# Carrying the four own blocks of the transposed probabilities by transfers in the inner head groups

## The diff under test

In the inner iterations all 16 (q, k) pairs of the probabilities go by transfers, the first eight from SP and the last eight from ScalarE's queue. The four VectorE transposes of the own blocks are gone, with their semaphore and TensorE's wait for it. The values keep their twelve transfers and four own transposes. The first and the last iteration of each half are as before.

```diff
-FROM_SP = 7
+PROBS_MOVED = QUADS * QUADS * 16
+FROM_SP = 8
...
-        probs_own = sem("probs_own")
...
+        all_quads = [(q, k) for q in range(QUADS) for k in range(QUADS)]
         pairs_of_quads = [(q, k) for q in range(QUADS) for k in range(QUADS) if q != k]
...
                 sp.wait_ge(probs_blocked, moves(m, s))
-                for q, k in pairs_of_quads[:FROM_SP]:
+                for q, k in all_quads[:FROM_SP]:
                     sp.dma_start(prob_block(k, q), from_quad(0, q, k)).then_inc(probs_moved, 16)
...
                 act.wait_ge(probs_blocked, moves(m, s))
-                for q, k in pairs_of_quads[FROM_SP:]:
+                for q, k in all_quads[FROM_SP:]:
                     act.dma_start(prob_block(k, q), from_quad(0, q, k)).then_inc(probs_moved, 16)
...
-            def turn_own_probs(n):
-                dve.wait_ge(attn_done, n)
-                for q in range(QUADS):
-                    done = nc.vector.transpose(prob_block(q, q), own_block(soft_v, q))
-                done.then_inc(probs_own, 1)
...
-                    dve.wait_ge(probs_moved, moves(HALVES * INNER - 1, TICKS - 1) * MOVED)
+                    dve.wait_ge(probs_moved, moves(HALVES * INNER - 1, TICKS - 1) * PROBS_MOVED)
...
                     if inner:
                         turn_probs(tick0 + s)
-                        if not outputs:
-                            turn_own_probs(tick0 + s)
...
                     if outputs and inner:
                         add_output(done_half, done_it, done_g, 1)
-                        turn_own_probs(tick0 + s)
...
                     if inner:
-                        pe.wait_ge(probs_own, moves(m, s))
-                        pe.wait_ge(probs_moved, moves(m, s) * MOVED)
+                        pe.wait_ge(probs_moved, moves(m, s) * PROBS_MOVED)
```

## The program it belongs to

```python
q = (layernorm(x) @ Wq).reshape(32, 64, 32, 128).transpose(0, 2, 1, 3)
k = (ctx @ Wk).reshape(32, 64, 8, 128).transpose(0, 2, 1, 3)
v = (ctx @ Wv).reshape(32, 64, 8, 128).transpose(0, 2, 1, 3)
q = q * cos + rotate_half(q) * sin
k = k * cos + rotate_half(k) * sin
k, v = jnp.repeat(k, 4, axis=1), jnp.repeat(v, 4, axis=1)
scores = jnp.einsum('bhqd,bhkd->bhqk', q, k) / sqrt(128)
attn = softmax(where(mask == 0, -1e9, scores))
x = x + tanh(g_xattn) * (einsum('bhqk,bhkd->bhqd', attn, v) merged over heads @ Wo)
z = (layernorm(x) @ A_w.T).reshape(..., 64, 8)      # 64 experts of rank 8
out = (z * gate[..., None]).reshape(..., 512) @ B_w.T * 2.0   # gate: softmax of the top 16 experts
x = x + tanh(g_ffn) * out
```

## Baseline

| | |
|---|---|
| median of 3 runs | 1201.81 us (1199.35 to 1202.39) |
| profiled execution | 1202.24 us, span 1200.3 us |
| TensorE matmul busy | 1174.3 us, 98% of the span |
| VectorE busy | 892.8 us, 74% |
| ScalarE busy | 434.8 us, 36% |
| GpSimd busy | 468.1 us, 39% |
| chain that ended last | PE 89%, DVE 4%, POOL 2%, the rest 1% each or less |
| granted TensorE clock | 1.0 over the whole span |

### One profiled run, no edit

One profiled execution on the slowest core, in us unless ns is written; L12 is line 12 of the kernel. 1 busy time (PEld: TensorE's weight loads), 2 busy tenths in 40 slices (PEclk: granted clock), 3 DMA queues, 4 the chain that ended last, 5 costly groups with the idle time before them and its releaser, 6 DMA issues.

```text
span 1200.3 us, 22283 instructions
## 1 busy us (share of the span) xinstructions
PE 1174.3 (98%) x7668; PEld 956.8 (80%) x7668; DVE 892.8 (74%) x1693; ACT 434.8 (36%) x688; POOL 468.1 (39%) x278
## 2 busy tenths in 40 slices
PE   5999999999999999999999999999999999999998
PEld 4788888888888888877888888888888888878887
DVE  7878777777777787668777787777777777776653
ACT  4543324343333434344433434342334334431110
POOL 5552435344343434366343434242535344520000
PEclk9999999999999999999999999999999999999999
DMA  7421222222222222132112222222222222110001
GB/s 247 156 63 33 73 55 56 71 55 53 68 54 69 54 53 57 58 101 88 43 42 70 55 53 57 50 68 54 72 55 55 56 68 52 38 49 18 36 35 53
DMA packets 155867, 76.29 MB, mean 64 GB/s; under 512 B 139056, under 2 KB 139184, under 8 KB 155696
## 3 DMA queue, kind: packets, MB, share of 16 engines
q1 hardware_dynamic: 120032, 69.07, 20.0%
q10 hardware_dynamic: 35024, 4.54, 2.2%
q0 software_dynamic: 768, 2.10, 0.5%
HBM read 55.92 MB, written 4.19 MB: 50 GB/s over the span
## 4 chain that ended last, share of the span: by engine, by line
PE 89%; DVE 4%; POOL 2%; issue 1%; SPq 1%; ACT 1%; DMA 1%; DVEq 0%; ACTq 0%
PE proj_ps L1165 16%; PE proj_ps L1167 14%; PE proj_ps L1166 14%; PE y_ps L1165 10%; PE y_ps L1167 10%; PE y_ps L1166 10%; PE attn_ps L1431 5%; PE soft_ps L1350 5%; SPq L351 1%; PE attn_ps L1181 1%; POOL swapped L496 1%; DVE norm L820 1%; PE soft_ps L1300 1%; DMA resid<-x_dram 1%; DVE x_lo L825 1%
## 5 line engine op out<-in xcount | busy, mean ns | idle before, releaser
L496 POOL TENSOR_TENSOR swapped<-swapped,sin_t 128x512 f32<-128x512 f32 x160 | 234.0, 1464 | 534.0 <-ACT swapped L633 534.0
L1165 PE MATMUL proj_ps<-x_hi,wq_hi 128*128 128x512 f32 x512 | 207.4, 405 | 0.6 <-issue 0.3
L1165 PE MATMUL y_ps<-wo_hi,o_hi 128*128 128x512 f32 x512 | 200.7, 392 | 2.9 <-DVE resid L893 1.5
L1167 PE MATMUL proj_ps<-x_hi,wq_lo 128*128 128x512 f32 x512 | 200.3, 391 | 0.0
L1166 PE MATMUL proj_ps<-x_lo,wq_hi 128*128 128x512 f32 x512 | 199.5, 390 | 0.0
L1167 PE MATMUL y_ps<-wo_hi,o_lo 128*128 128x512 f32 x512 | 199.4, 389 | 0.0
L1166 PE MATMUL y_ps<-wo_lo,o_hi 128*128 128x512 f32 x512 | 199.2, 389 | 0.0
L728 ACT CAST o_hi<-attn_ps 128x512 fp32r<-128x512 f32 x128 | 68.7, 589 | 303.2 <-PE attn_ps L1431 303.2
L893 DVE SCALAR_TENSOR_TENSOR resid<-y_ps,gate_gain,resid 128x512 f32<-128x512 f32 x128 | 95.3, 745 | 75.3 <-PE y_ps L1167 75.3
L632 ACT COPY swapped<-proj_ps 64x512 f32<-64x512 f32 x160 | 93.4, 583 | 139.6 <-PE proj_ps L1167 136.6
L860 DVE TENSOR_TENSOR q_rot<-proj_ps,swapped 128x512 f32<-128x512 f32 x128 | 88.3, 690 | 44.3 <-DVE proj_ps L844 25.2
(11 more groups left out here) (132 smaller groups left out, 1873.1 us busy)
## 6 DMA issues: line engine op xcount, KB each, us to landing
raw<-wo_dram SPq DMA_DIRECT2D x32, 512.0 KB, 3.4
raw<-wq_dram SPq DMA_DIRECT2D x30, 512.0 KB, 3.3
raw<-wkv_dram SPq DMA_DIRECT2D x15, 512.0 KB, 3.4
v_tok<-straight SPq DMA_DIRECT2D x372, 16.0 KB
prob_t<-straight SPq DMA_DIRECT2D x336, 16.0 KB, 1.8
raw<-ctx_t_dram SPq DMA_DIRECT2D x8, 512.0 KB, 5.5
out_dram<-q_rot SPq DMA_DIRECT2D x16, 256.0 KB, 2.0
prob_t<-straight ACTq DMA_DIRECT2D x240, 16.0 KB, 1.9
```

The costliest lines, as they stand in the source:

```text
L496: nc.gpsimd.tensor_tensor(swapped[:, u % 2, :], swapped[:, u % 2, :], sin_t[:, g * GROUP:(g + 1) * GROUP], ALU.mult).then_inc(sin_done, 1)
L1165: nc.tensor.matmul(ps, l_hi, r_hi, start=begin and i == 0, stop=False)
L1167: done = nc.tensor.matmul(ps, l_lo, r_hi, start=False, stop=end and i == len(parts) - 1)
```

## Forecast, written ahead of the run

The prediction took TensorE to bound the kernel and summed 1201.8 + 19 + 2 = 1223 us, stating 1222 us, range 1208 to 1231 us. The 7 us from VectorE's relief was not in the sum.

## Measured

Slower: a run takes 2.2% more time than it did.

The changed kernel takes 1227.99 us (median of 4 runs, 1226.37 to 1228.46) against 1202.03 us before (median of 4 runs), a ratio of 1.0217 with a 95% interval of 1.0201 to 1.0233. The profiled execution has a span of 1226.3 us against 1200.3 us, with the granted clock at 1.0 in both.

A forecast was written before the change was run, and what follows sets the result against it.

The forecast's parts named there:

- The main cause: Inner ticks 1 and 3: three more ScalarE issues, 2.0 us per tick, delay K1's or K0's swap and the next scores.
- Its size: Next tick's scores after ticks 1 and 3: start some 0.8 us later, 24 x 0.8 = 19 us.
- VectorE's relief: Four transposes removed per inner tick: can only close the hole before V projections in ticks 1 and 3, 24 x 0.3 = 7 us.
- Tick 2 waits on its last transfer: Tick 2's attention: SP's transfers begin 2 us later, so it waits perhaps another 0.2 us, 12 x 0.2 = 2 us.
- The passes were taken as all alike: Inner passes: costs counted as 24 and 12 equal ticks, with no term for first passes or tick 0.
- The other way out: ScalarE's three issues fit its waits for matmuls, K1 meets the scores, only the V1 hole closes: 1195 us; chance of faster 0.08.

## Looking back

### Why the prediction was right

The prediction said 1222 us within 1208 to 1231 us and a clear loss; the kernel took 1227.99 us against 1202.03 us. Point by point:

- **The main cause: three more transfer issues on ScalarE hold back the swap of K1 and K0 (ticks 1 and 3).** Right. ScalarE runs in program order, each issue takes about 0.65 us, and behind the eight of them stands the half swap of the key projection, from which a chain leads over VectorE's cosine product, V's transposes and K's rotation to the scores that open the next tick. That swap moved by 1.95 us and the end of K's rotation by 1.61 us, the slack ahead of the scores was 1.0 us, and TensorE waited on K 23 times, 22.4 us in sum. With the issues shifted to eight on ScalarE and four on SP, and no transfer added, the kernel took 1223.54 us, 21.0 us more than before. With all sixteen transfers, but five on ScalarE in ticks 1 and 3, it took 1207.64 us, and no scores waited on K.
- **Its size, 0.8 us in each of 24 ticks, 19 us.** Right: in a steady pass these ticks grew by 0.74 and 0.76 us, which makes 18 us; over all 24 they grew by 19.0 us, of which some 1.3 us is the excess of two ticks of the first loop.
- **VectorE's relief of 1.2 us per tick can only close a hole of 0.3 us before the V projections, 7 us.** Right. The sum of the prediction left these 7 us out and gave no reason; the runs show that this was correct. With the own blocks left out altogether the kernel took 1195.97 us, 6.5 us less than before. In the changed kernel the hole is closed too, but TensorE then only waits longer for K: tick 1 takes 17.02 us with the relief and 17.04 us without it, with eight issues on ScalarE both times.
- **Tick 2 waits on its last transfer, 0.2 us each, 2 us.** The mechanism is right, the term was sized too small: over the twelve passes tick 2 grew by 6.3 us. The output weights are rounded behind the late swap, so SP starts its twelve value transfers later, and then has eight instead of seven for the probabilities. The wait is 0.4 us in a steady pass, which would make 5 us, and the first passes add to it. From the start of the last issue to the attention that awaits it 2.1 us pass, where the median to landing of 1.9 us had been used. Either half alone costs nothing: with the swap late but four issues on SP, or with the swap in time and eight, tick 2 of the steady passes takes 16.0 us.
- **The passes were taken as all alike, and tick 0 as unchanged.** This was missing, and with tick 2 it is where the forecast was 6 us short. Steady passes grew by 1.7 to 2.0 us, 12 x 1.9 = 23 us, but the first pass of each loop grew by 3.7 and 3.5 us, and tick 3 of the second pass by 1.6 us where 0.6 to 0.8 us is the rule. From the first to the last scores of its 24 ticks, the first loop grew by 14.0 us and the second by 12.5 us; by ticks, 1 and 3 grew by 19.0 us, tick 2 by 6.3 us and tick 0 by 1.2 us. The rest of the kernel took 0.5 us less, which leaves the 26 us of the result. In the first pass of the first loop, seven issues on ScalarE took 6.3 us where 4.6 us is usual, and its tick 2 waited 1.44 us on a transfer. In the first tick of each loop the probabilities' transfers begin 8.4 us behind the scores, where the later ticks 0 have 7.3 to 7.4 us; that tick grew by 0.35 and 1.0 us.
- **The other way out, 1195 us, if ScalarE's issues fitted into its waits.** They don't: ScalarE's wait for K1's matmuls was used up already. In the kernel before they ended at about 315.1 us and the fifth issue at 315.91 us, so all of three more issues is delay. (The prediction called the end of these matmuls long before the swap at 316.09 us; it was 1.0 us, which is enough.)

On the pages: the Trainium skill says in "DMA: Bandwidth & Descriptors", section "Issuing engines are not separate DMA queues", that starting transfers from several engines saves only the sequencer's time to start them, "which is usually small relative to the DMA itself". The traces agree that this time is what the split moves about, but here it was not small: eight issues hold a queue for 5.1 us, in a tick of 16 us, beside 1.9 us to landing. And the Trainium skill's "Perfetto Trace Analysis", section "What 'DMA-bound' means", counts the issuing engine's sequencer, when its track is solid DMA slices, among the things that can bind a DMA-bound kernel. The trace agrees in part: 13% of the chain that ended last are issues of SP and 6% issues of ScalarE, while the transfer engines were busy to about two tenths in the inner passes. But neither queue is solid: in a pass of 66.5 us SP's issues take 35.6 us and ScalarE's 20.0 us, and what bound was where in the program they stand.

### What to carry to other kernels

An issue of a small transfer costs its engine some 0.64 us in program order, and no busy time shows it, so before moving work to transfers look at what stands next in the program of the engine that issues them, and how much slack that has. Here 1.2 us taken from an engine that did not bound the kernel bought 6.5 us at most, and 2.0 us put ahead of a copy with 1.0 us of slack cost 21 us. A list of issues can be divided otherwise in each tick: the same sixteen transfers took 1227.99 us or 1207.64 us, by which engine issued three of them in half of the ticks.

### What the runs showed of the hardware that was not expected

- The same list of issues can take longer in single ticks. In the changed kernel SP's eight issues took 6.22 us in tick 2 of the first pass and 5.12 us in a later one, and ScalarE's seven 6.32 us and 4.58 us:

```profile
135.90 6.32 ACTq L640 DMA_DIRECT2D prob_t<-straight  x7
...
137.00 6.22 SPq L347 DMA_DIRECT2D prob_t<-straight  x8
```

  In tick 3 of the second pass it was 5.71 us and 6.19 us (all eight). It is no trait of every first pass: in that of the second loop the lists of eight took 5.1 to 5.5 us. These places fall together with records of the two transfer queues whose kind the profile gives as "instruction" (q8 and q14): one of each between 136 and 144 us, one of q8 between 222 and 226 us, and none from 231 to 490 us, where no list of eight took over 5.34 us. That the one causes the other was not tried.
- Two kernels with quite different waits took the same time, 1227.99 and 1228.66 us: one waited 22.4 us on K and 8.5 us on transfers, the other 29.1 us on transfers alone. The list of waits tells them apart where the time doesn't.
